# Causal mask of the transposed scores moved from TensorE to the probabilities, with paired products and spread result blocks

**Profiler page.** One profiled execution on the slowest core, in us unless ns is written; L12 is line 12 of the kernel. 1 busy time (PEld: TensorE's weight loads), 2 busy tenths in 40 slices (PEclk: granted clock), 3 DMA queues, 4 the chain that ended last, 5 costly groups with the idle time before them and its releaser, 6 DMA issues.

```text
span 971.1 us, 21673 instructions
## 1 busy us (share of the span) xinstructions
PE 846.1 (87%) x7074; PEld 561.3 (58%) x7074; DVE 555.9 (57%) x1631; ACT 471.8 (49%) x958; POOL 451.5 (46%) x646
## 2 busy tenths in 40 slices
PE   3799999999999319888158999999999999999995
PEld 2365555555556218778134566666666567777774
DVE  2778888888894363333268867676766432233321
ACT  2166767777665103333213555556555644444441
POOL 5334545455333127776355645454543343334440
PEclk8599999999997559999657999999999999999998
DMA  3454545452301027776642332323232000000000
GB/s 101 135 142 121 146 114 149 109 152 88 115 25 56 11 103 252 288 280 234 171 128 69 92 109 86 115 83 114 84 113 71 3 1 11 12 11 11 11 11 22
DMA packets 70857, 95.96 MB, mean 99 GB/s; under 512 B 8067, under 2 KB 58531, under 8 KB 66179
## 3 DMA queue, kind: packets, MB, share of 16 engines
q1 hardware_dynamic: 68291, 89.95, 30.0%
q0 software_dynamic: 2496, 5.12, 2.0%
HBM read 51.74 MB, written 19.33 MB: 73 GB/s over the span
## 4 chain that ended last, share of the span: by engine, by line
PE 70%; DVE 10%; POOL 8%; issue 6%; DMA 5%; ACT 1%; SPq 1%; POOLq 0%; DVEq 0%; ACTq 0%
PE banks L1604 12%; PE banks L1589 10%; PE banks L1569 10%; PE banks L1779 8%; PE banks L1770 7%; PE banks L1586 4%; PE banks L1546 3%; PE banks L1566 3%; PE banks L1614 3%; DVE nmax L1173 2%; POOL routed_y L853 2%; POOL work L846 2%; DMA work<-routed_x,token 2%; DMA q_stack<-qk_dram 2%; PE banks L1704 1%
## 5 line engine op out<-in xcount | busy, mean ns | idle before, releaser
L1173 DVE TENSOR_REDUCE nmax<-banks 128x2 f32<-128x512 f32 (+1 forms) x448 | 299.8, 686 | 122.7 <-PE banks L1569 119.6
L972 ACT ACTIVATE stage<-banks 128x512 f32<-128x512 f32 x448 | 261.6, 598 | 169.9 <-PE banks L1589 167.7
L1569 PE MATMUL banks<-k_stack,q_stack 72*128 72x256 bf16 (+1 forms) x1024 | 181.2, 271 | 11.5 <-DMA q_stack<-qk_dram 6.2
L1589 PE MATMUL banks<-q_stack,k_stack 75*128 75x256 bf16 (+1 forms) x1024 | 174.8, 264 | 0.0
L1604 PE MATMUL banks<-stage,v 128*32 128x256 f32 (+1 forms) x2048 | 152.4, 370 | 0.1
L1589 PEld LDWEIGHTS banks<-q_stack,k_stack 75*128 75x128 bf16 x1024 | 86.0, 99 | 65.8 <-ACT stage L972 35.0
L1569 PEld LDWEIGHTS banks<-k_stack,q_stack 72*128 72x128 bf16 x1024 | 92.1, 101 | 52.0 <-DVE nmax L1173 23.4
L1779 PEld LDWEIGHTS banks<-late 128*128 128x128 f32 x768 | 98.9, 192 | 38.2 <-issue 38.2
L775 POOL TENSOR_TENSOR work<-work 128x512 f32<-128x512 f32 x32 | 37.1, 1158 | 157.1 <-DVE work L1165 157.1
L1080 ACT ACTIVATE late<-banks,late 128x512 f32<-128x512 f32 x96 | 66.0, 687 | 83.0 <-PE banks L1770 83.0
L1779 PE MATMUL banks<-late 128*128 128x128 f32 x768 | 99.8, 275 | 0.0
(11 more groups left out here) (199 smaller groups left out, 1297.1 us busy)
## 6 DMA issues: line engine op xcount, KB each, us to landing
late<-late SPq DMA_DIRECT2D x39, 578.0 KB, 3.5
k_stack<-qk_dram SPq DMA_DIRECT2D x96, 192.0 KB
q_stack<-qk_dram SPq DMA_DIRECT2D x96, 192.0 KB
qk_dram<-work SPq DMA_DIRECT2D x64, 192.0 KB, 2.3
late<-L_ffn_W SPq DMA_DIRECT2D x16, 256.0 KB, 6.0
late<-routed_y SPq DMA_DIRECT2D x8, 256.0 KB, 4.7
out<-x SPq DMA_DIRECT2D x7, 256.0 KB, 2.3
x<-L_attn_x SPq DMA_DIRECT2D x3, 512.0 KB, 8.0
```

What stands on the lines that cost most here:

```text
L972: act.activation(probs[:, m % RING, j:j + heads, q0:SEQ], ps_st[:, a.bank(b, u, T_BANKS), 0:heads * (SEQ - q0)].rearrange("p (h q) -> p h ...
L1173: dve.tensor_reduce(nmax[:, b.pair, qt, h:h + heads], ps_s[:, a.bank(b, u, S_BANKS), :].rearrange("p (h k) -> p h k", h=heads), AX.X, ALU.max,
L1569: last = pe.matmul(bank[:, h, :], q_stack[0:STACK, b.ring, h0 + h, qt * P:(qt + 1) * P], k_stack[0:STACK, b.ring, h0 + h, 0:keys], start=n ...
L1589: last = pe.matmul(bank[:, h, :], k_stack[0:SHIFT + PARTS, b.ring, h0 + h, kt * P:(kt + 1) * P], q_stack[0:SHIFT + PARTS, b.ring, h0 + h, ...
```

**Old kernel.**

- time before, median of 3 runs: 967.83 us
- the profiled execution, its own time: 972.87 us
- its span in the trace: 971.1 us
- PE, matmuls, busy: 846.1 us (87%)
- DVE, VectorE, busy: 555.9 us (57%)
- ACT, ScalarE, busy: 471.8 us (49%)
- POOL, GpSimd, busy: 451.5 us (46%)
- PE's share of the chain that ended last: 70%

**Computes.**

```python
x = x + _layernorm(_L0_attn_ref(_layernorm(x), W_qkv, W_o, b_o))   # 16 heads of 8, no mask
x = x + _layernorm(_L0_ffn_ref(_layernorm(x), ...))                # one of 8 experts per token, output times its gate
x = x + _layernorm(_L1_attn_ref(_layernorm(x), W, b))              # 16 heads of 8, causal, no output projection
x = x + _layernorm(_L1_ffn_ref(_layernorm(x), ...))                # 2 experts by top-1, and a shared one

# the causal attention
att = jnp.einsum('bhtd,bhsd->bhts', q, k) / math.sqrt(D)
causal = jnp.tril(jnp.ones((T, T), dtype=bool))
att = jnp.where(causal, att, -jnp.inf)
att = jax.nn.softmax(att, axis=-1)
y = jnp.einsum('bhts,bhsd->bhtd', att, v)
```

**Patch.** The transposed scores are no longer masked on TensorE. Instead the probabilities of the diagonal squares are masked after the exponential: for the first key tile of each quarter of the heads VectorE takes the minimum with a tile that holds a huge number where the key may be seen and 0 elsewhere (`mask_early`), for the second one GpSimd writes zeros with a select (`mask_late`). The two probability products of a quarter now stand side by side in one slot. The cast to the high bf16 part of queries and keys goes from VectorE to ScalarE, in both attention stages. The eight result blocks are no longer multiplied with their gates (the gate goes into the epsilon of their norm), and three of them are taken in before iteration 1, the others in every second iteration from there. In the causal stage GpSimd's post-norm moves from the end of its iteration to before the split of the maxima. The diff, cut to its core:

```diff
         lasts = [max(u for u, unit in enumerate(self.units_T) if unit[0] == m) for m in range(PVS)]
-        self.pv_slot = [u + 2 for u in lasts]
+        self.lasts = lasts
+        self.pv_slot = [lasts[m + 1 - m % 2] + (3 if causal else 2) for m in range(PVS)]
         if causal:
-            at = {"xn": 0, "qk": 2, "o_late": 3, "v": 6, "max": 9, "o_early": 10}
+            at = {"xn": 0, "qk": 2, "o_late": 4, "v": 6, "max": 9, "o_early": 10}
             self.norm_early = 11
...
         ident_bf = sb("ident_bf", [P, P], BF16)
         mask_q = sb("mask_q", [P, P], BF16)
-        mask_k = sb("mask_k", [P, P], BF16)
+        mask_k = sb("mask_k", [P, P])
         neg_half = sb("neg_half", [P, 4])
...
-        RESULTS_IN = {-3: (1,), -2: (2, 3), -1: (4, 5), 0: (6, 7)}
+        RESULTS_IN = {-3: (1, 1), -1: (2, 0), 1: (3, 1)}
...
             for i in range(-4, 2):
                 before(i)
-                iteration(*attention_schedule(a, i, i), i)
+                iteration(*attention_schedule(a, i, i), i, RESULTS_IN.get(i) if a.causal else None)
             turns = (BATCHES - 5) // RING
             with eng.Fori(0, turns) as turn:
                 for j in range(RING):
-                    iteration(*attention_schedule(a, turn * RING + (2 + j), 2 + j))
+                    results_of = (turn * (RING // 2) + (4 + j // 2), j // 2) if a.causal and j % 2 else None
+                    iteration(*attention_schedule(a, turn * RING + (2 + j), 2 + j), None, results_of)
             for i in range(2 + RING * turns, BATCHES + 1):
...
             for k in range(BLOCKS):
                 sp.dma_start(results[:, k * TPK:(k + 1) * TPK, :],
-                             routed_y[k * BLOCK:(k + 1) * BLOCK, :].rearrange("(t p) d -> p t d", p=P)).then_inc(rt.loaded[k], 16)
+                             routed_y[k * BLOCK:(k + 1) * BLOCK, :].rearrange("(t p) d -> p t d", p=P))\
+                    .then_inc(rt.loaded[k] if k < 4 else rt.loaded_rest, 16)
...
             pool.memset(ident[:], 0.0).then_inc(consts_pool, 1)
             pool.memset(mask_q[:], 0.0).then_inc(consts_pool, 1)
-            pool.memset(mask_k[:], 0.0).then_inc(consts_pool, 1)
+            pool.memset(mask_k[:], -MASKED).then_inc(consts_pool, 1)
             pool.memset(neg_half[:], -0.5).then_inc(consts_pool, 1)
...
             pool.affine_select(out=mask_q[:], in_=mask_q[:], compare_op=ALU.is_ge, fill=MASKED, base=0,
                                pattern=[[-1, P]], channel_multiplier=1).then_inc(consts_pool, 1)
-            pool.affine_select(out=mask_k[:], in_=mask_k[:], compare_op=ALU.is_ge, fill=MASKED, base=0,
+            pool.affine_select(out=mask_k[:], in_=mask_k[:], compare_op=ALU.is_ge, fill=0.0, base=0,
                                pattern=[[1, P]], channel_multiplier=-1).then_inc(consts_pool, 1)
...
                     pool.tensor_tensor(qk_parts[:, b.pair, :, 2, :], qk_rest[:, b.pair], qk_parts[:, b.pair, :, 1, :], ALU.subtract)\
                         .then_inc(sig.split_lo, 1)
+                def mask_late(b, quarter):
+                    m = quarter * TPB + 1
+                    wait_alone(pool, sig.probs, a.through(b, a.lasts[m]), consts)
+                    p = probs[:, m % RING, :, P:SEQ]
+                    pool.affine_select(out=p, in_=p, compare_op=ALU.is_ge, fill=0.0, base=0, pattern=[[0, HPQ], [1, P]],
+                                       channel_multiplier=-1).then_inc(sig.masked_late, 1)
...
                     pool.tensor_tensor(xs, xs, t[:, q], ALU.add).then_inc(sig.x_out, 1)
-                def iteration(prepare, project, find_max, fold_max, attend, finish, i=None):
-                    results_in = RESULTS_IN.get(i, ()) if a.causal else ()
+                def iteration(prepare, project, find_max, fold_max, attend, finish, i=None, result=None):
                     routes = {} if a.causal else {13: ((), (0, 1)), 14: ((2,), (3, 4)), 15: ((5, 6), ())}
                     routes_first, routes_next = routes.get(i, ((), ()))
+                    if a.causal and finish:
+                        mask_late(finish, 3)
+                    if a.causal and attend:
+                        mask_late(attend, 0)
                     if project:
                         split_low(project)
+                    if a.causal and attend:
+                        mask_late(attend, 1)
                     for k in routes_first:
                         route_rstd(k)
-                    for k in results_in[:1]:
-                        route_post(k)
+                    if result is not None:
+                        route_post(result[0])
+                    if finish and a.causal:
+                        post_norm(finish)
                     if fold_max:
                         split_max(fold_max)
                     for k in routes_next:
                         route_rstd(k)
-                    for k in results_in[1:]:
-                        route_post(k)
-                    for k in results_in[:1]:
-                        route_add(k)
+                    if result is not None:
+                        route_add(result[0])
+                    if a.causal and attend:
+                        mask_late(attend, 2)
                     if prepare:
                         pre_norm(prepare)
-                    if finish:
+                    if finish and not a.causal:
                         post_norm(finish)
-                    for k in results_in[1:]:
-                        route_add(k)
                 run_attention(pool, a, iteration, before)
...
                             act.activation(qk[:, b.pair, s, :], ps_shared[a.shared["qk"]][:, SEQ * s:SEQ * (s + 1)], ACT.Copy).then_inc(sig.qk_sb, 1)
+                def split_hi(b):
+                    act.wait_ge(sig.qk_sb, 2 * (b.n + 1))
+                    after(act, sig.k_bounced, 16 * (b.n - 1))
+                    after(act, sig.q_bounced, 16 * (b.n - 1))
+                    act.activation(qk_parts[:, b.pair, :, 0, :], qk[:, b.pair], ACT.Copy).then_inc(sig.split_hi, 1)
                 def v_out(b):
...
                     act.activation(onT[:], ps_shared[a.shared["on"]][:, 0:SEQ], ACT.Copy).then_inc(sig.onT_sb, 1)
-                def iteration(prepare, project, find_max, fold_max, attend, finish, i=None):
+                def iteration(prepare, project, find_max, fold_max, attend, finish, i=None, result=None):
                     for slot in range(a.slots):
-                        if slot == 2 and finish:
+                        if slot == a.at["o_late"] - 1 and finish:
                             o_out(finish, 1)
...
                         if slot == a.at["qk"] and project:
                             qk_out(project)
+                        if slot == a.at["qk"] + 1 and project:
+                            split_hi(project)
                         if slot == a.at["max"] and fold_max:
...
                 run_tiles(act, tile_xT, tile_hidden, None)
-            def gate_results(k):
-                act.wait_ge(rt.loaded[k], 16)
-                for t in range(k * TPK, (k + 1) * TPK):
-                    act.activation(results[:, t, :], results[:, t, :], ACT.Copy, scale=gate[:, t:t + 1]).then_inc(rt.gated, 1)
-            def neighbours(i):
-                if i == -4:
-                    act.wait_ge(rt.gates, 1)
-                    gate_results(0)
-                else:
-                    for k in RESULTS_IN.get(i, ()):
-                        gate_results(k)
             attention(att[0], arrange_next)
             routed()
-            attention(att[1], neighbours)
+            attention(att[1])
...
                         .then_inc(stats, 1)
-            def block_moments(k, pair, stats, aggregated, ready):
+            def block_moments(k, pair, stats, aggregated, ready, gated=False):
                 wait_alone(dve, stats, TPK * (k + 1), consts)
                 for t in range(TPK):
                     dve.bn_aggr(r_mv[:, pair, t, :], r_st6[:, pair, t, :]).then_inc(aggregated, 1)
                 dve.wait_ge(aggregated, TPK * (k + 1))
                 block = bass.ds(k * TPK, TPK)
-                dve.tensor_scalar(r_ve[:, block], r_mv[:, pair, :, 1], EPS, None, ALU.add).then_inc(ready, 1)
+                if gated:
+                    dve.tensor_tensor(r_ve[:, block], r_mv[:, pair, :, 1], gate_eps[:, block], ALU.add).then_inc(ready, 1)
+                else:
+                    dve.tensor_scalar(r_ve[:, block], r_mv[:, pair, :, 1], EPS, None, ALU.add).then_inc(ready, 1)
                 dve.tensor_scalar(r_nmean[:, block], r_mv[:, pair, :, 0], -1.0, None, ALU.mult).then_inc(ready, 1)
-            def route_post_stats(k):
-                dve.wait_ge(rt.gated, TPK * (k + 1))
-                block_stats(k, k % 2, results, rt.post_stats)
-            def route_post_moments(k):
-                block_moments(k, k % 2, rt.post_stats, rt.post_mv, rt.post_ve)
-            def route_post_norm(k):
```

(70 more changed lines are left out.)

**Forecast.** It took TensorE, waiting for GpSimd's late split of the maxima, to bound the causal stage: about 22 us lost against about 10 gained at the start and some 3 from pairing, forecast 978 us, 945 to 1000 in 8 of 10 cases.

**Effect.** The kernel now needs 5.3% more time.

The changed kernel takes 1022.81 us (median of four runs, 1019.49 to 1024.25); beside it the kernel before took 967.97 us. The ratio is 1.053, with a 95% interval from 1.046 to 1.061: slower, as forecast, but by 55 us where the forecast had 10 us, and beyond the upper end of its range. The profiled execution has a span of 1022.5 us, against 971.1 us before.

A forecast was written before the change was run, and what follows sets the result against it.

The forecast's parts named there:

- TensorE has the limit, and its masks are worth 1.8 us a batch, not their busy time: Causal stage: TensorE never rests; removing its twelve mask products is worth near 1.8 us a batch, 29 us over sixteen.
- GpSimd is done with the split of the maxima 14.0 us into the iteration, three behind TensorE: Causal stage, GpSimd: 5.9 start + 4.4 splits + 0.65 mask + 3.0 post-norm = 14.0 us; TensorE needs the maxima at 10.9.
- Then 3.5 us of slots follow, so a batch takes 17.5 us: Causal stage, TensorE behind the transposition of the maxima: 3.5 us of slots remain, making a batch 17.5 us, 1.2 more.
- Twelve full iterations lose 22 us: Causal stage: longer batches, plus some 1.5 us GpSimd work for a spread result block in five iterations, lose about 22 us.
- The lighter start gives about 10 us: Start of the causal stage: five result blocks and gate multiplications no longer crowd the first iterations, about 10 us gained.
- Pairing the probability products gives some 3 us: Both attention stages: pairing the probability products gains some 3 us.
- The strongest way to the other side: all mask time gained, about 930 us: Causal stage: GpSimd's chain hides behind TensorE's other work; with the lighter start about 930 us; chance of faster 0.30.

**Why the forecast had the right side and too small a size.**

**The main cause.** The change puts GpSimd's post-norm (four operations, 3.0 us) ahead of the split of the row maxima, and TensorE stands still for 3.6 us in the mean in fourteen iterations of the causal stage until that split is done (50.0 us in all, 1.3 us before). Behind each of these pauses TensorE's clock falls, which costs about 2 us more an iteration. This order alone, made in the kernel before, costs 50 us (1019.26 against 968.97 us); with the order alone put back the changed kernel takes 963.94 us in place of 1022.81.

**TensorE has the limit, and its masks are worth 1.8 us a batch, not their busy time.** Both parts of this step fit the traces. TensorE was busy for 149.8 of 150 us in the steady part of the stage before. It came to the transposition of the maxima 12.4 us into an iteration; after the change, without ten of the masks, it stands there after 10.8 us (631.35 to 642.18 us), where the forecast had 10.9. No kernel left out these masks alone.

**GpSimd is done with the split of the maxima 14.0 us into the iteration, three behind TensorE.** The forecast added this up from the split of queries and keys, a mask, the post-norm and the split of the maxima. Right in the mechanism, a little short in size: it was 14.6 us in one iteration (631.35 to 645.91 us) and 15.4 in one that takes in a result block (610.56 to 625.99), and the wait 3.5 to 3.8 us. Part of the excess is GpSimd operations drawn out while VectorE does a mask. Timeline of VectorE, then of GpSimd, after the change:

```profile
624.92 0.68 DVE L1194 TENSOR_TENSOR stage<-stage,mask_k 128x512 f32<-128x512 f32 x1
```

```profile
624.26 0.22 POOL L801 CAST nmax_parts<-nmax 128x32 bf16<-128x32 f32 x1
...
625.00 0.67 POOL L805 CAST nmax_parts<-nmax_rest 128x32 bf16<-128x32 f32 x1
```

Two casts of one size, 0.22 us and, beside the mask on VectorE, 0.67 us. The Trainium skill says in "SBUF — State Buffer", section "Who interferes with whom", that a VectorE instruction with two inputs in SBUF contends with a GpSimd instruction that reads SBUF; the 0.45 us here agree.

**"Then 3.5 us of slots follow, so a batch takes 17.5 us."** This is the step that failed: an iteration takes 20.5 us, 4.2 more than before, where the forecast had 1.2 more. The slots of TensorE's program behind the wait took 5.55 us, at a granted clock of 0.54: the sum priced them at the clock of a TensorE that never rests, and the wait itself takes that clock away. With the pause filled by products that nothing reads the clock stayed at 1.00, the stretch from the transposition of the maxima to that of the next normed input took 3.8 us in place of 5.8 (0.3 of them a wait for a DMA, so the 3.5 us were right for the full clock), and the kernel took 1007.65 us in place of 1022.81, although TensorE did more. The 20.5 us add up as 16.3 before, less 1.8 of masks, plus 3.7 of wait, plus 2.0 of slower clock, and about 0.3 more; the waits for VectorE's row maxima (1.3 us in two iterations) are of that size. The Trainium skill, "TensorE: Matmul & The Clock Gate", section "What's actually happening", calls the throttled clock the default that activity releases; these rows agree, with 0.54 behind the pause and 1.00 in the stretch after it.

**Twelve full iterations lose 22 us.** The number of iterations was right: twelve waited 3.4 to 3.8 us. Their loss was too small in the sum, for the reasons above, and two iterations behind the last projection wait as well (1.6 and 4.7 us), because the post-norm still stands ahead there. The fifteen iterations between the first and the last split of the maxima lost 51.7 us.

**The lighter start gives about 10 us.** The causal stage reached its first split of the maxima 8.8 us earlier. How much of that is the spread result blocks is open: the last transposition of the routing, ahead of that stage, starts anywhere between 307.6 and 313.1 us in the traces of the changed kernel and of five variants that are the same up to there. Counted from that transposition the first split comes 195 to 200 us later in these six, and 205.4 us later in the kernel before (202.2 with its order alone changed), so the stretch with the routed layer and the first iterations is some 2 to 10 us shorter.

**Pairing the probability products gives some 3 us.** No run shows this term. At that last transposition the kernel before stands at 311.5 us, inside the spread of the six, so the traces show no gain in the first attention stage, and nothing separates it in the causal one.

**Not in the sum at all.** At the end of the stage TensorE waits 9.0 us for masks, 8.0 of them for masks that stand behind the work for the last layer's first block in GpSimd's order; that stretch is 8.2 us longer.

**The strongest way to the other side: all mask time gained, about 930 us.** With the order put back the kernel reached 963.94 us only. The four masks a batch on VectorE, 0.76 us each, fill it to nine tenths (134.65 of 150 us, 103.51 before); TensorE waits for it, its clock falls behind some of these waits, and an iteration takes 16.3 us again. With GpSimd's masks left out as well it still took 16.2 us, with VectorE's left out in their place 15.5 us. So of the 1.8 us that the masks were to give, 0.8 goes to VectorE's new masks. The other 1.0 us is not shown to have one cause; in that last kernel TensorE still waited about 0.6 us an iteration for VectorE's row maxima and 0.5 for the DMA of the transposed maxima.

**What to carry to other kernels.**

When work moves to an engine that was off the critical path, follow that engine's program order to the one result that the limiting engine waits for, and count everything that stands ahead of it; moving two lines there cost 50 us. Price the work behind a new wait on TensorE at the clock that the pause leaves, which here added half as much as the wait itself. Before an operation is taken from the limiting engine, add its new home's busy time per iteration: with the order put back VectorE went from 69% to 90%, and its masks took back 0.8 of the 1.8 us an iteration.

**What the runs showed of the hardware.**

Behind a pause of TensorE of 2.4 us the clock fell: with the order alone changed in the kernel before, the 5.5 us behind such a pause ran at a mean of 0.69, part of them at the lower level, with products at 0.43 us from start to start that take 0.22 elsewhere. Much shorter waits went ahead of a fall too. In the changed kernel with the order put back, waits of 0.90 us and 0.55 us on VectorE, 2.8 us apart, were followed by 7.1 us at 0.54 (from 642.92 us); two waits of the same lengths 32 us earlier left the clock at 1.00. A GpSimd select over 128x512 float32 took 0.63 us, about the 0.61 of a cast of that size, and 1.09 us beside a VectorE mask.
